# Second projection's and routing's loops written out, with constants in the waits

### What does this kernel compute?

```python
x = x + layernorm(attention(layernorm(x), w_q, w_k, w_v, w_o))   # 16 heads of 64, causal
x = x + layernorm(ffn(layernorm(x), ...))

def ffn(x):
    h = rmsnorm(x, ln1_w)
    q, k, v = split(h @ wqkv.T)            # 16 query heads, 4 key/value heads of 16
    q, k = rope(q), rope(k)
    x = x + causal_attention(q, k, v) @ wo.T
    h = rmsnorm(x, ln2_w)
    topw, topi = top_k(softmax(h @ gate_w.T), 2)      # 8 experts, 2 for each token
    topw = topw / sum(topw)
    return x + sum over the two experts e of topw[e] * ((silu(h @ w1[e].T) * (h @ w3[e].T)) @ w2[e].T)
```

### Which lines change?

Every `Fori` of the second projection (TensorE, VectorE, ScalarE, GpSimd and the DMA issuer) and of routing (TensorE, ScalarE, VectorE) becomes a loop of the Python program that builds the kernel. Each turn is then a stretch of instructions of its own, and the slices and the values that the semaphores are compared with are constants. The order of the instructions and the values are as before.

```diff
--- before.py
+++ after.py
@@ -809,7 +809,7 @@
         def pairs(eng, step):
 
             step(0, 0)
-            with eng.Fori(0, NR // 2 - 1) as u:
+            for u in range(NR // 2 - 1):
                 step(u * 2 + 1, 1)
                 step(u * 2 + 2, 0)
             step(NR - 1, 1)
@@ -822,7 +822,7 @@
             for dst, src in ((Wq, w_qkv), (cos, cos2), (sin, sin2)):
                 sp.dma_start(dst[:, :, :], src).then_inc(s["w_in"], 16)
             sp.dma_start(ln[:, :], ln1).then_inc(s["w_in"], 16)
-            with sp.Fori(0, NT // 4) as g:
+            for g in range(NT // 4):
                 for i in range(4):
                     sp.wait_ge(s["third_set"], g * 8 + 2 * i + 10)
                     sp.dma_start(stack_dram[bass.ds(g * 4 + i, 1), :, :].rearrange("t p w -> (t p) w"),
@@ -1706,7 +1706,7 @@
             turn(0)
             project(0)
             turn(1)
-            with pe.Fori(1, NG - 1) as g:
+            for g in range(1, NG - 1):
                 project(g)
                 turn_normed(g - 1)
                 turn(g + 1)
@@ -1776,7 +1776,7 @@
             feed(0)
             feed(1)
             spread(0)
-            with act.Fori(1, NG - 1) as g:
+            for g in range(1, NG - 1):
                 feed_normed(g - 1)
                 feed(g + 1)
                 spread(g)
@@ -1842,7 +1842,7 @@
                         dve.tensor_scalar(HN[i][:, u, :], tile_of(A2, r * 2 + u), std[:, bass.ds(r * 2 + u, 1)], None,
                                           ALU.mult).then_inc(s["h_ready"], 1)
 
-            with dve.Fori(0, NG) as g:
+            for g in range(NG):
                 first(g)
             link = counted(dve, s["step"], 0)
             dve.wait_ge(s["lg_copied"], NR + 2)
```

### Where does the old version spend its time?

One profiled execution on the slowest core, in us unless ns is written; L12 is line 12 of the kernel. 1 busy time (PEld: TensorE's weight loads), 2 busy tenths in 40 slices (PEclk: granted clock), 3 DMA queues, 4 the chain that ended last, 5 costly groups with the idle time before them and its releaser, 6 DMA issues. The chain is left out here.

```text
span 2703.1 us, 45876 instructions
## 1 busy us (share of the span) xinstructions
PE 2348.3 (87%) x12882; PEld 1428.3 (53%) x12882; DVE 1705.7 (63%) x4480; ACT 1463.9 (54%) x3225; POOL 1055.0 (39%) x1827
## 2 busy tenths in 40 slices
PE   4999999999999999999837599999999747999990
PEld 2556566555665556555523233333333545888870
DVE  5776763777556773677259677777776365444445
ACT  3566653666456663666338477777777443333332
POOL 0344442455344443455406222222222044555543
PEclk7999999999999999999869699999999867999995
DMA  3011010011001010011123311111110621111115
GB/s 105 17 29 29 25 44 15 19 29 45 25 19 29 25 44 15 19 29 29 27 70 160 105 35 35 35 35 35 35 35 18 207 90 51 52 52 52 52 46 189
DMA packets 141572, 135.56 MB, mean 50 GB/s; under 512 B 74400, under 2 KB 111008, under 8 KB 139680
## 3 DMA queue, kind: packets, MB, share of 16 engines
q1 hardware_dynamic: 132128, 113.84, 14.0%
q0 software_dynamic: 9216, 18.96, 2.4%
HBM read 87.58 MB, written 33.88 MB: 45 GB/s over the span
## 5 line engine op out<-in xcount | busy, mean ns | idle before, releaser
L288 POOL TENSOR_TENSOR a_A<-a_A,a_P 128x512 f32<-128x512 f32 (+3 forms) x320 | 316.0, 988 | 290.1 <-PE a_O L594 279.3
L1234 ACT ACTIVATE b_P<-b_SC 128x512 f32<-128x512 f32 (+3 forms) x768 | 328.9, 499 | 162.9 <-PE b_SC L1337 161.4
L442 ACT ACTIVATE a_P<-a_SC 128x512 f32<-128x512 f32 (+3 forms) x640 | 292.0, 469 | 202.6 <-PE a_SC L577 195.6
L500 DVE CUSTOM_DVE_ANT_0 a_MX<-a_MX,a_causal 128x128 f32<-128x128 f32 (+3 forms) x512 | 248.7, 502 | 154.9 <-PE a_MX L646 149.4
L576 PE MATMUL a_SC<-a_QR,a_KR 128*128 128x512 f32 (+3 forms) x768 | 318.4, 418 | 4.4 <-DMA a_QS<-a_minusT 2.9
L1176 POOL TENSOR_SCALAR_AFFINE_SELECT b_P<-b_P 128x128 f32<-128x128 f32 x512 | 146.2, 292 | 443.4 <-ACT b_P L1234 433.7
L1284 DVE CUSTOM_DVE_ANT_0 b_MX<-b_MX,b_causal 128x128 f32<-128x128 f32 (+3 forms) x512 | 248.7, 499 | 79.8 <-PE b_MX L1386 77.5
L646 PE MATMUL a_MX<-a_KR,a_QR 128*128 128x512 f32 (+3 forms) x768 | 282.9, 377 | 17.3 <-DVE a_peak L500 14.2
L1386 PE MATMUL b_MX<-b_K,b_Q 96*128 96x512 bf16 (+3 forms) x768 | 251.2, 339 | 42.8 <-ACT b_Q L1245 14.8
L327 POOL TENSOR_SCALAR_AFFINE_SELECT a_P<-a_P 128x128 f32<-128x128 f32 x448 | 143.8, 327 | 345.7 <-ACT a_P L442 342.3
L577 PE MATMUL a_SC<-a_QS,a_KS 65*128 65x512 f32 (+3 forms) x768 | 265.5, 350 | 0.0
(11 more groups left out here) (266 smaller groups left out, 4439.0 us busy)
## 6 DMA issues: line engine op xcount, KB each, us to landing
a_inv<-inv_rows SPq DMA_DIRECT2D x128, 128.0 KB, 2.9
stack_rows<-p_stk SPq DMA_DIRECT2D x32, 480.0 KB, 2.7
a_W<-in_w_pair SPq DMA_DIRECT2D x34, 384.0 KB, 3.7
b_stk<-stack_rows SPq DMA_DIRECT2D x136, 96.0 KB, 2.1
W<-in_w SPq DMA_DIRECT2D x8, 1024.0 KB, 7.4
c_E<-done_rows SPq DMA_DIRECT2D x8, 1024.0 KB, 6.8
n_x<-in_x SPq DMA_DIRECT2D x4, 1024.0 KB, 9.4
a_xT<-hold SPq DMA_DIRECT2D x4, 1024.0 KB, 4.8
```

What stands on the lines that cost most here:

```text
L288: eng.tensor_tensor(acc[h][c][:, a:], acc[h][c][:, a:], buffer(n, h)[:, a:], ALU.add).then_inc(added[h], 1)
L442: act.activation(buffer(n, h)[:, a:], SC[h][:, a:], ACT.Exp, scale=DH1 ** -0.5).then_inc(s["exp_done"], 1)
L500: dve.tensor_tensor_reduce(MX[c % MAX_BANKS1][:, 0:w], MX[c % MAX_BANKS1][:, 0:w], causal[:, BANK - w:], 1.0, 3 * NEG, ALU.add, ALU.max, p ...
L1234: act.activation(probs[k % RING2][:, a:], SC[k % SCORE_BANKS][:, a:], ACT.Exp, scale=DH2 ** -0.5).then_inc(s["exp_done"], 1)
```

### What were the times without the change?

| | |
|---|---|
| time, median of 3 runs | 2705.66 us (2704.0 to 2706.12) |
| the profiled execution | 2704.81 us, its span 2703.1 us |
| busy, share of the span | TensorE 87%, VectorE 63%, ScalarE 54%, GpSimd 39% |
| second projection, matmuls of L1050 | first starts at 1414.1 us, last at 1496.7 us |
| 1411 to 1502 us, busy | TensorE 61.16, VectorE 77.95, ScalarE 73.04, GpSimd 56.40 us; granted clock 0.91 |
| routing, matmuls of L1684 | first starts at 2112.5 us, last at 2185.0 us |
| 2110 to 2202 us, busy | TensorE 71.52, VectorE 46.01, ScalarE 43.52, GpSimd 29.80 us; granted clock 0.83 |

### Faster or slower?

About level: a run takes 0.35% less time than it did.

| | before | after |
|---|---|---|
| time, median of 7 runs | 2705.66 us (2702.36 to 2707.41) | 2696.4 us (2691.85 to 2701.62) |
| ratio | | 0.9965, 95% interval 0.9954 to 0.9976 |
| the profiled execution | 2704.81 us, span 2703.1 us | 2694.23 us, span 2692.5 us |
| instructions | 45876 | 44549 |
| second projection, first matmul to first score of the second attention | 1414.1 to 1520.1: 106.0 us | 1410.2 to 1511.1: 100.9 us |

The two stages that were changed give 5.1 and 2.5 us, 7.6 us together. The trace of after is also 3.9 us ahead where the projection begins, in code that is the same in both. That is drift between executions: over the eight traces of this study the first statistics of the projection (L872) begin at 1362.1 to 1370.7 us, and two kernels with the looped projection (1364.6, 1364.9) are ahead of two with the written-out one (1370.1 both).

A forecast was written before the change was run, and what follows sets the result against it. Prediction: rings of short instructions across engines, no single engine filled, bind both loops; 5.6 us (projection) plus 8.4 us (routing) make 14 us off 2705.7, giving 2691.7 us, range 2684 to 2699.

The forecast's parts named there:

- two rings of short instructions: Second projection and routing loops: no single engine fills them; short instructions pass between VectorE, ScalarE, GpSimd and TensorE.
- registers cost time between instructions: Both loops: computed addresses, computed wait values and the branch back cost time; written-out copies show the price.
- 0.4 us for a step of the projection, 5.6 us in all: Second projection: up to 0.8 us of a 5.5 us step, counted as 0.4 us for 14 steps, 5.6 us.
- 1.4 us for each of six looped routing turns, 8.4 us: Routing: 1.0 us from waits at four squares plus some 0.4 us, over six looped turns, 8.4 us.
- the late turns may give less because GpSimd splits the weights: Routing after about 2166 us: GpSimd splits expert weights, VectorE's own instructions stretch; no size given.
- what is gained passes through to the end: Expert selection after routing: serial, begins when routing ends, so the gain reaches the end in full.
- The rival, stalls from fetching code that had been reread in a loop: Some 20 looped turns: 1.1 us stall each eats the 14 us and costs 8 more, 2713 us; slower 0.04.

### Why the prediction had the direction right and the size of routing wrong

The kernel went from 2705.66 to 2696.4 us, 9.3 us less, because computed addresses, computed wait values and branches went from two rings of short instructions. Both stages gave some of it. The projection's step fell from 5.36 to 5.06 us, 14 times, and over all traces the stage is 4.0 us shorter. Routing gave 2.5 us in the pair of traces and 4.7 us by the means of two traces of each form, so which stage gave more is not settled. It did not give the 17 us that its turns could give, because the experts' weights are loaded and then split in the same turns: with the loads and the splitting moved behind the turns, the written-out routing took 67.3 us against 84.6 us looped. Before the change the DMA engines were already 95% busy in these turns.

- **That registers cost time between instructions, and that the written-out copies in the kernel before show the price: right.** An undisturbed routing turn went from 9.34 to 6.99 us. With the weight loads moved behind the turns all turns did, and the stage took 67.3 us against 84.6 us with loops.
- **0.4 us for a step of the projection, 5.6 us in all: right in mechanism, somewhat high.** It is 0.30 us for a step, 4.2 us. Over four traces with the looped and four with the written-out projection, first matmul to first score of the next stage is 105.6 to 106.0 us and 100.9 to 102.4 us (102.2 to 102.4 us without the one trace whose first matmuls left the lower clock 1.1 us sooner). VectorE itself got 0.8 us faster in a step as read, but ScalarE and GpSimd close the ring at 5.06 us.
- **1.4 us for each of six looped routing turns, 8.4 us: this step failed, twice over.** A turn that nothing disturbs loses 2.35 us, more than forecast. The sum had counted ScalarE's idle time at the squares and VectorE's at the branch. It took the idle time for all four squares, where it stands ahead of three (the first waits for VectorE's sum, L1829). And it left out the 0.50 us ahead of VectorE's normalisation (L1842), the reciprocal's wait for the square root (0.53 to 0.27 us) and VectorE's four instructions that prepare the next turn's input (L1822), which went from 1.81 to 1.38 us. But the stage lost only 2.5 us in the pair, 4.7 us by the means. A turn with weight loads moves two loads of 1,024 KB and four transfers of 256 KB (two pairs of tiles staged, two stored), 3.1 MB; at the 322 to 372 GB/s of the two traces that takes 8.5 to 9.8 us (an estimate from those rows). A looped turn of 9.3 us just covers it, one of 7 us does not: TensorE then waited up to 3.8 us for a staged tile, and its projection matmuls behind the wait took 6.2 us where they take 3.7, at the lower clock level. From the issue of the first load to GpSimd's first instruction on the loaded weights it was 39.3 us before and 40.0 us after. That the transfers set this time is argued from these figures; that the loads and the splitting that follows them took the gain is shown by moving them, as the next point tells.
- **That the late turns may give less because GpSimd splits the weights: right, but it was the smaller part and was not in the sum.** With the splitting alone moved behind the turns routing is 7.9 us shorter written out than looped (78.7 against 86.6 us), with the loads moved too 17.3 us. So 9.4 us of what is missing at routing go with the loads, and 5.4 us with the splitting if the pair's 2.5 us is taken, 3.2 us with the means' 4.7 us. These are single traces, and one slow turn of the looped kernel is worth 2.7 us of them, so the loads' share is between 9 and 12 us and the splitting's is the less certain. While GpSimd splits, four L1822 take 4.01 us and not 1.38, whether written out or not, and a turn takes 11.7 us written out and 11.1 to 13.6 us looped.
- **That what is gained passes through to the end: right.** The selection begins 11.3 us earlier, the experts' first matmul 11.3 us, the last sums of the combine (L2184) 10.6 us. In each of these 3.9 us were there before the projection began.
- **The rival, stalls from fetching code that had been reread in a loop: it did not come.** The two instruction queues carried 112 and 123 packets after, 109 and 119 before, and with the loads out of the way the written-out turns repeat at 6.98 to 7.08 us.

The range of 2684 to 2699 us held the time in part by luck, because two errors met: the turns gave more than was read, and the weights took more than was asked. The step that should have been made is to ask, for each turn, what else has to be finished in it; the DMA share of that stretch would have said it.

The Trainium skill, "DMA: Bandwidth & Descriptors", under "Issuing engines are not separate DMA queues", says that the DMAs of all issuing engines run on the same 16 DMA engines and interleave. All of routing's transfers are issued by SyncE here, so no run tests the part on other issuing engines. That the transfers share the DMA engines the traces show: a pair of staged tiles landed in 2.3 us at the median with the loads out of the turns and in 7.3 us among them in the looped form, in 2.4 and 4.9 us written out. The Trainium skill, the same page, under "Specifications", puts the ceiling of the SBUF side at 435 GB/s; the stretch of 20 us with the long wait moved 372 GB/s, and 5.6 us within it 398 GB/s.

The Trainium skill, "SBUF — State Buffer", under "Who interferes with whom", says that VectorE and GpSimd share one pair of ports, held by one instruction at a time. By that the trace agrees in kind, with 4.01 us for 1.38 at L1822 while GpSimd splits; that the ports are the reason no run here shows.

### What carries over to other kernels?

Where a ring of short instructions sets the time, loops with register addresses and register waits cost 0.3 us in a step of 5.4 us and 2.35 us in a turn of 9.3 us here, and a written-out turn of the same kernel shows the price in advance. Before that price is multiplied by the turns, look at the DMA share and at the background work of the stretch: at 95% there is almost nothing left for a shorter turn, and faster engines then wait for the transfers. A wait costs more than its length when TensorE comes out of it at the lower clock level.

### What did the runs show that was not expected?

- A wait of 3.84 us for a tile cost about 9 us. From one projection (L1684) to the next TensorE took 13.45 and 9.51 us around it (2118.25, 2131.70, 2141.21), where an undisturbed written-out turn takes 6.99 us. The wait is 3.84 us of that, and the matmuls at the lower clock level are 5.0 us: 1.97 for 1.04 us (L1675), 3.42 for 1.85 us (L1702) and 6.22 for 3.70 us (L1684).
- Shorter waits went with the lower level too: 1.64 us in the written-out kernel with the splitting behind the turns, 1.78 us in the kernel before (the matmuls of L1702 then took 3.42 us). But the length of one wait does not decide it: in the looped kernel with the loads behind the turns TensorE waited 1.57 or 1.58 us for VectorE in several turns and kept the full clock, and in the looped kernel with the splitting behind the turns one turn ran at the lower level with no wait for a tile.
- Routing's length followed the landing of the weights: landing to selection was 37.3 us in both written-out kernels and 38.8 us in both looped ones, while the landing itself, counted from the first transpose, moved between 50.1 and 55.6 us: 50.1 and 53.7 us written out, 54.7 and 55.6 us looped. Two traces of the same written-out routing differ by 3.6 us for that reason alone.
